# Last destination tile of a graph convolution: 232 products in a branch, written out or as a loop on TensorE

### Which function is being tuned?

```python
xw = x @ W
norm = dinv[s] * dinv[d]
msg = norm[:, None] * xw[s]
out = jax.ops.segment_sum(msg, d, num_segments=n_nodes)
return out + b
```

### What does the change do?

The loop over the 29 source tiles inside the branch of `aggregate_last` becomes a loop that TensorE itself runs, with the tile number in a register. The four products of the last source tile stay as they are. Nothing outside the branch is changed.

```diff
             with pe.If(flag > 0):
                 pe.wait_ge(low_loaded, 16 * T)
-                for i in range(T - 1):
+                with pe.Fori(0, T - 1) as i:
+                    one = bass.ds(i, 1)
                     for h in range(2):
                         for k in range(K):
-                            pe.matmul(bank[:, k], y[:, i, h, k * P:(k + 1) * P], clow[:, i, 0:LAST], start=False, stop=False)
+                            pe.matmul(bank[:, k], y[:, one, h, k * P:(k + 1) * P].rearrange("p t n -> p (t n)"),
+                                      clow[:, one, 0:LAST].rearrange("p t n -> p (t n)"), start=False, stop=False)
                 for k in range(K):
                     pe.matmul(bank[:, k], y[0:UP + LAST, T - 1, 0, k * P:(k + 1) * P], clow[0:UP + LAST, T - 1, 0:LAST],
                               start=False, stop=False)
```

### What does the profiler show before the change?

How to read it: one execution, slowest core, us unless ns; L and a number is a source line. 1 busy time by engine, 2 the same in 40 slices (tenths; PEclk the granted TensorE clock), 3 DMA queues, 4 the chain that set the end, 5 groups by cost and what they waited for, 6 DMA issues and landing times. The chain is left out here.

```text
span 1925.1 us, 35073 instructions
## 1 busy us (share of the span) xinstructions
PE 1834.5 (95%) x11935; PEld 951.0 (49%) x11935; DVE 1360.2 (71%) x3614; ACT 807.4 (42%) x2133; POOL 574.9 (30%) x714
## 2 busy tenths in 40 slices
PE   7699999999999999999999999999999999999945
PEld 4355555555555555554544444444454444444422
DVE  5996899999999999996243333333333888777887
ACT  2334788888888888884111111111110000000046
POOL 4022455555555555560000000000001222222223
PEclk9699999999999999999899999999999999999979
DMA  7153011111111111112012111111112444444329
GB/s 252 45 175 110 27 52 50 43 43 43 42 43 43 43 42 43 43 42 84 0 67 80 61 61 61 61 61 61 61 63 90 150 133 147 139 147 140 131 41 128
DMA packets 57022, 151.46 MB, mean 79 GB/s; under 512 B 15809, under 2 KB 16065, under 8 KB 56882
## 3 DMA queue, kind: packets, MB, share of 16 engines
q1 hardware_dynamic: 35682, 110.41, 16.3%
q10 hardware_dynamic: 16416, 29.89, 4.9%
q0 software_dynamic: 4784, 9.34, 3.2%
HBM read 97.04 MB, written 52.58 MB: 78 GB/s over the span
## 5 line engine op out<-in xcount | busy, mean ns | idle before, releaser
L1037 PE MATMUL ps<-regionA,regionZ 128*128 128x512 f16 (+1 forms) x2880 | 607.9, 361 | 2.5 <-DVE regionZ L1539 1.9
L1385 POOL TENSOR_SCALAR regionB<-col,regionB 128x128 f16<-128x128 f16 x469 | 351.9, 762 | 271.7 <-PE ps L1047 257.0
L1037 PEld LDWEIGHTS ps<-regionA,regionZ 128*128 128x128 f16 x2880 | 257.7, 98 | 252.5 <-issue 1.6
L896 PE MATMUL ps<-regionA,regionZ 128*128 128x512 f16 x1682 | 368.6, 379 | 2.0 <-DVE regionZ L1764 2.0
L896 PE MATMUL ps<-regionB,regionZ 128*128 128x512 f16 x1682 | 367.8, 379 | 0.0
L896 PEld LDWEIGHTS ps<-regionA,regionZ 128*128 128x128 f16 x1682 | 164.4, 98 | 200.3 <-DVE regionZ L1764 2.5
L896 PEld LDWEIGHTS ps<-regionB,regionZ 128*128 128x128 f16 x1682 | 164.6, 98 | 192.4
L1688 DVE SCALAR_TENSOR_TENSOR regionZ<-ps,f_z,rows 128x512 f32<-128x512 f32 x30 | 22.5, 751 | 279.3 <-PE ps L910 264.0
L1518 DVE TENSOR_SCALAR regionB<-col,regionB 128x128 f16<-128x128 f16 x938 | 219.7, 274 | 0.0
L1254 ACT CAST regionB<-ps 128x240 f16<-128x240 f32 x469 | 167.2, 357 | 100.7 <-PE ps L1047 98.0
L1515 DVE TENSOR_TENSOR regionB<-col,regionB 128x240 f16<-128x240 f16 x469 | 195.9, 418 | 0.3 <-issue 0.3
(11 more groups left out here) (261 smaller groups left out, 2055.5 us busy)
## 6 DMA issues: line engine op xcount, KB each, us to landing
regionZ<-counts_dram SPq DMA_DIRECT2D x59, 960.0 KB, 4.7
counts_dram<-regionB SPq DMA_DIRECT2D x30, 928.0 KB, 3.7
regionZ<-in_x ACTq DMA_DIRECT2D x56, 256.0 KB, 2.8
mix_dram<-regionZ SPq DMA_DIRECT2D x30, 256.0 KB, 2.7
regionZ<-mix_dram ACTq DMA_DIRECT2D x30, 256.0 KB, 3.0
out<-regionZ ACTq DMA_DIRECT2D x28, 256.0 KB, 2.1
out<-regionZ POOLq DMA_DIRECT2D x28, 256.0 KB, 5.0
regionA<-in_W SPq DMA_DIRECT2D x3, 1024.0 KB, 14.2
```

The costliest lines, as they stand in the source:

```text
L896: ins = pe.matmul(ps[:, b, :], cbuf[:, b, i, :], y[:, i, h, :], start=(i == 0 and h == 0), stop=False)
L1037: ins = pe.matmul(ps[:, 2 + g % SB, 0:n], gparts[:, b, l, k, :], xparts[:, r, k, a:a + n], start=(k == 0 and l == 0 and r == 0), stop=(k = ...
L1385: ins = pool.tensor_scalar(lowhot[:, u % RING, q], col16[:, 0:P], column(low, t, u, q), None, ALU.is_equal)
```

### What were the times without the change?

| | |
|---|---|
| time, median of 3 runs | 1926.95 us (1925.45 to 1927.13) |
| the profiled execution: its own time | 1926.84 us |
| its span in the trace | 1925.1 us |
| instructions | 35,073 |
| TensorE busy (PE) | 1834.5 us, 95%, 11,935 products |
| VectorE busy (DVE) | 1360.2 us, 71% |
| ScalarE busy (ACT) | 807.4 us, 42% |
| GpSimd busy (POOL) | 574.9 us, 30% |
| mean granted clock of TensorE | 0.979 of full speed |
| idle time of PE before L938, put down to issue | 7.4 us, 2 times |

### Did it help?

New time over old: 0.9961, so close to no change.

| | before | after |
|---|---|---|
| time, median of 7 runs each, on one chip | 1926.43 us (1923.12 to 1927.43) | 1918.67 us (1917.00 to 1919.96) |
| ratio, 95% interval | | 0.9961 (0.9952 to 0.9971) |
| span of the profiled execution | 1925.1 us | 1916.9 us |
| instructions in the span | 35,073 | 35,068 |
| PE idle before L938 (L940 after), put down to issue | 7.4 us | 0 |

The kernel became 7.76 us faster (5.6 to 9.2 us by the interval of the ratio), although hardly an instruction that runs is different. The forecast was 1920.8 us with a range from 1919.0, so the time lies 0.3 us under the range.

What follows compares the result with a forecast made beforehand. TensorE was taken as the limit up to the second convolution's end, with VectorE waiting for it. First jump 3.3, clock 1.35 and second jump 1.5 sum to 6.15 us, giving 1920.8 us, range 1919.0 to 1925.0 us.

Steps and rivals of the forecast that it cites:

- The wait falls to about 1 us: At the first convolution's jump over 236 products, idle time falls from 4.31 us to about 1 us, giving 3.3 us.
- Long products queued ahead hide a jump: Ordinary aggregations' branch shows no idle time behind 512-column products of 0.22 us; products of 0.027 us before the long jump hide nothing.
- The idle time costs clock: Behind the first jump the granted clock is 0.64; 12 products of L110 take 4.10 us instead of 2.75 us, sparing 1.35 us.
- The second jump is worth 1.50 us: In the second convolution the 3.14 us jump counts only as far as VectorE starts late on L945: at most 1.50 us.
- The case with no wait left: If no wait remains at the shortened branches, the gain is 7.2 us and the time 1919.8 us.

### Why the prediction had the main mechanism right and the size wrong

The main cause of the 7.76 us is shown: in the first convolution TensorE stood still at the branch over 236 products that are never executed, 4.31 us in the profiled run, and the clock that fell behind it cost another 1.34 us; with some tenths of a us beside them the place is 6.14 us shorter. That lies inside the interval of the gain, 5.6 to 9.2 us; where the other 1.6 us come from is not shown. With the loop in that call alone the kernel took 1917.63 us, as fast as with both (1918.67 us); with the loop in the other call alone it took 1924.54 us, no faster than the old kernel beside it (1923.89 us).

**The wait falls to about 1 us.** This is the step that failed. The prediction left 1 us of wait at the shortened branch and so counted 3.3 us at the first jump; the wait is 0, and the term measured 4.31 us. The branch instruction takes 0.22 us where it took 4.83 us, and the sequencer reaches it about 0.4 us before TensorE runs out of products. A written-out branch cut to 60 products had waits of 0 and 0.49 us, one of 116 products 2.22 and 3.32 us, one of 236 products 2.83 to 4.31 us in six readings. The length of the jump makes the wait, not the loop as such, though not by length alone: one branch over 59 products took 4.54 us, and one over 233 took 0.34 us. The Trainium skill ("Runtime: NRT & Kernel Launch", section "Instruction fetch mechanics") states that a taken branch whose target lies outside the window of code already brought in must wait for a transfer. The traces are in line with it: the slow branches over 116 and more products took 2.7 to 4.8 us, and at the first jump of the kernel before two packets of code moved within 1.2 us of the branch's start. That the transfer is what ended the wait is argued and not shown, since the branch ended only 3.6 us behind those packets.

**Long products queued ahead hide a jump.** This held. With the branch lengthened to 233 products behind 58 products of 512 columns, branches of 3.50 and 3.73 us left no idle time; one that followed another jump after 14 products left 1.59 us of 4.83 us. The one run of that kernel took 1917.89 us. In the 38-column stage, where 232 products are done in 6 us, the sequencer reached the branch only 0.4 to 0.6 us ahead.

**The idle time costs clock.** The prediction took 1.35 us from 12 products in 4.10 us against 2.75 us; spared were 1.34 us. This price is not fixed: it was 2.79 us behind a wait of 3.69 us, 1.5 us behind one of 2.83 us, and nothing behind one of 2.22 us.

**The second jump is worth 1.50 us.** The profile after shows 1.58 us on that path, but the runs do not bear it out as the worth of the jump: with the wait of 4.25 us put back there alone, VectorE was late by 0.85 us and the time did not rise, as far as intervals of about 2 us can tell; with 56 products put into an earlier branch, so that all code behind it moved, VectorE was not late at all behind a wait of 3.13 us. The 1.50 us had been read as the jump's alone, but it took a separate stop of 1.69 us further on as well: without either of the two VectorE would not have been late. That second stop stands in the trace of the kernel before and in none of the other seven, the one with only the code moved among them.

**The range.** The case with no wait left was named, with 7.2 us and 1919.8 us, and it is the one that came. Of the 2.1 us between the forecast and 1918.67 us, 1.0 us is the wait that was left standing. Another 0.5 us is the starting point: the forecast began from 1926.95 us, the median of three runs, and the median of seven is 1926.43 us. The last 0.6 us has no term, or 2.1 us if the second jump was worth nothing. The lower end of the range left 0.8 us under the case with no wait, which was too little: the seven runs of the kernel after spread over 3.0 us and those of the kernel before over 4.3 us, and a clock that falls or not after nearly the same wait of 2 us moves a run by 1.7 us.

What stays open: why 116 products waited for half in one call and fully in the other, why one jump over 233 products took 0.34 us, and why one over 59 products took 4.54 us. How far code is brought in ahead at a given moment was not measured.

### What carries over to other kernels?

Code that is never executed can have a price where a jump over it meets an engine with only short work queued: keep such a branch short, for instance with a loop inside it. Look in the profile for idle time put down to issue right behind a branch, and for the duration of the branch instruction itself; where the queue ahead holds microseconds of work, as in the ordinary aggregations here, a branch of 3.5 us cost nothing. Price such a wait with the clock that may fall behind it. Where another engine sets the time, count only what that engine is late by, and look whether a second stop shares in it.

### What did the runs show of the hardware?

Code that is jumped over is brought in all the same: 82 packets of instructions with both long branches, 80 with either one, 78 with none, and 84 with none of them but with four other branches that were 174 products longer each.

After nearly equal waits the granted clock may fall or not: after 2.12 us on VectorE 58 products of 512 columns took 14.38 us (granted clock 0.53 in the 3 us around and behind the wait's end), after 2.03 us they took 12.69 us. The length of the wait did not decide it: after 2.46 us, in the kernel with 116 products in the branch, they took 12.69 us too.

A branch taken 14 products after another can be slow even when it is short: one over 59 products took 4.54 us, where the median of the 58 such branches in its trace was 0.21 us and the branch at the same place in the kernels before and after took under 0.4 us.
